# Row maxima of an attention kernel: first pairs of head chunks of all tiles ahead of the second pairs, with a semaphore of their own for the query rows

## The chip, the cores and the metric

The kernel runs on one core of a Trainium2 chip. The time is the device time of one execution in microseconds (us), and the number compared is the median of several executions. The kernel before took 897.8 us (median of 3 runs, 896.42 to 897.82). One further execution was recorded by the hardware profiler: it took 898.47 us, with a span of 896.6 us in the profile.

A core has five engines with queues of their own: TensorE (PE) multiplies matrices, VectorE (DVE) and ScalarE (ACT) work on elements, GpSimd (POOL) too, and SyncE (SP) issues DMAs. They wait for each other by semaphores only.

## The reference, cut to what matters

One block of cross-attention and one quantised feed-forward block, each added to its input. `x` is 2 x 2048 tokens of 512 channels, the context has 154 keys per batch, and there are 16 heads of 32 channels.

```python
def attention(x, context, mask, Wq, Wkv, Wproj, bproj):      # x is layer-normed
    q = (x @ Wq).reshape(B, N, 16, 32).transpose(0, 2, 1, 3)
    k, v = split(context @ Wkv)                               # 16 heads each
    attn = einsum('bhnd,bhmd->bhnm', q, k) * 32 ** -0.5
    attn = where(mask[:, None], -finfo.max, attn)
    attn = softmax over the 154 keys and one extra slot of score 0
    return (attn @ v).reshape(B, N, 512) @ Wproj + bproj

def ffn(x):                                                   # x is layer-normed
    h = layernorm(x, g, b)
    h = quant_int8(h, scale from the 0.995 quantile of |h|) @ ternary(w1).T
    h = gelu(h)
    return quant_int8(h, scale from the 0.995 quantile of |h|) @ ternary(w2).T

x = x + attention(layernorm(x), ...)
x = x + ffn(layernorm(x))
```

## The kernel before, in words

The 4096 tokens are 32 tiles of 128, in 8 groups of 4 tiles (`GT = 4`). The first phase, some 550 us of the span, is attention: `group(g, ...)` on PE, `turn(g, ...)` on DVE and POOL, one after the other for g = 0 to 7. Groups 0 and 7 are written out, groups 1 to 6 come from loops. Then come the first quantile, the hidden layer, the second quantile and the output layer, which the change does not touch.

The order of work on an engine is the order in which it is written; nothing is rescheduled. For a group g from 1 on PE does this, in this order:

1. Row maxima (`scores_for_max`, L1589). The heads are 4 chunks of 4 heads. A unit is one tile and one pair of chunks: four mask products (L1607) write a quad (4 of the 8 PSUM banks), then eight products of query rows and keys (L1612) are added. DVE reduces the quad to 8 maxima per token (L1117). There are 8 units; they alternate between `quad0` and `quad1`, and from the third on each waits for the reduction that frees its quad (`dve_max`). The second unit waits for the projected sums of tiles 0 and 1 of group g-1 (`dve_x1`, L1099 on DVE), since their products stand in banks of `quad1`.
2. The output projections of tiles 2 and 3 of group g-1 (`project`, L1577), with the transposes of the maxima (L1711) between them.
3. For each of the four chunks: masks (L1628 for four banks, L1633 for the fifth), scores with the maxima taken in (L1637, L1640), later the sums and weighted values (`weigh_chunk`, L1649 to L1661). The first chunk waits for tiles 2 and 3 of `dve_x1` ahead of the mask products of banks 2 and 3, and for the maxima's way through DVE and two small DMAs (L400, semaphore `mst_in`) ahead of L1637.
4. The queries of group g+1 (`project_q`, L1683): chunks 0 and 1, then chunks 2 and 3.
5. The output projections of tiles 0 and 1 of group g (L1577). Then group g+1 begins.

The query rows `qst` of group g+1 are put together while step 4 and 5 run. ACT reads each chunk out of PSUM (L730, `act_q`), DVE makes its low part (L1105, `dve_ql`), and from there they go in two ways: by 20 DMAs on SP's queue (`stack_q`, L393, all counted by `qst_in`), and by 12 copies on ACT (L735, `act_qst`), which are all for chunks 2 and 3. The 20 DMAs stand in five parts of four; the first three parts are all that chunks 0 and 1 need.

The wait that starts a group stands in `group`, L1698: it asks for all 20 DMAs and all 12 copies. POOL meanwhile makes the weights ternary (L574, L576), from `dve_x1` of tile 1 on, and goes on with L547, L548, L581 and L540 once the maxima are out (`dve_mt`).

Of the kernel before, what the change touches and what calls it, by code (L numbers as in the profile page):

```python
# [14 lines left out]
GT = 4  # L15
# [99 lines left out]
def build(nc, x, ctx_in, mask, wq, wkv, wproj, bproj, ln_g, ln_b, w1, w2, c_mats, c_f32, c_bits, out):  # L115
# [12 lines left out]
    with ctx:  # L128
# [207 lines left out]
        def max_unit(k, first):  # L336

            return (k % GT, k // GT, quads[(k + 1) % 2]) if first else (k // 2, k % 2, quads[k % 2])

# [15 lines left out]
        def _(sp):  # L355
# [29 lines left out]
            def stack_q(g):  # L385
# [4 lines left out]
                for rows, c0, c1, part, ready in parts:  # L390
                    sp.wait_ge(S[ready], CC * g + c1)
                    for i in range(HPC):
                        sp.dma_start(qst[D * rows:D * (rows + 1), HPC * c0 + i:HPC * c1:HPC, :],  # L393
                                     part[D * i:D * (i + 1), c0:c1, :]).then_inc(S["qst_in"], 16)

# [1141 lines left out]
        def _(pe):  # L1537
# [51 lines left out]
            def scores_for_max(g, b, first):  # L1589


                for k in range(2 * GT):
                    t, cp, quad = max_unit(k, first)
                    if first and k % GT == 0:

                        pe.wait_ge(S["qst_in" if cp else "qst_in0"], 16 * HPC * 2)
                        pe.wait_ge(S["dve_qst"], 2 * HPC * (cp + 1))
                        pe.wait_ge(S["act_qst"], HPC + 2 * HPC * (cp + 1))
                    if k == 1:
                        if first:  # L1600
# [16 lines left out]
            def scores_chunk(g, b, c, first=False):  # L1617

                if c == 0:
                    pe.wait_ge(S["ld_maskT"], 32 * (g + 1))  # L1620
                for i in range(HPC):
                    if c:
                        pe.wait_ge(S["act_exp"], 20 * g + 5 * (c - 1) + i + 1)
                    elif first:
                        pe.wait_ge(S[("dve_v", "act_v", "dve_mt", "act_v")[i]], 2 if i == 3 else 1)
                    elif i >= 2:
                        pe.wait_ge(S["dve_x1"], GT * (g - 1) + i + 1)
                    mm(bank[i], neg_id, maskT[:, 0:GW], start=True, stop=True)  # L1628
                if c:
                    pe.wait_ge(S["act_exp"], 20 * g + 5 * c)  # L1630
                elif first:
                    pe.wait_ge(S["dve_kT"], CC + 1)
                mm(bank[4], rep, maskT[:, GW:2 * GW], start=True, stop=True)  # L1633
                if c == 0:
# [62 lines left out]
            def group(g, b, first=False, last=False):  # L1697
                if not first:  # L1698
                    pe.wait_ge(S["qst_in"], 16 * HPC * (5 * g + 2))
                    pe.wait_ge(S["act_qst"], 3 * HPC * g + 5 * HPC)  # L1700
                scores_for_max(g, b, first)
# [247 lines left out]
```

## Time and profile before

| | us |
|---|---|
| median of 3 runs | 897.8 |
| lowest, highest | 896.42, 897.82 |
| the profiled execution | 898.47 |
| its span in the profile | 896.6 |
| PE busy | 770.3 (86%) |
| DVE busy | 726.1 (81%) |
| ACT busy | 538.6 (60%) |
| POOL busy | 272.3 (30%) |
| mean DMA rate | 144 GB/s |

The profile's page has the busy time of each engine, and a chain: the work that ended last, followed back at each step to what released it. The timeline of an engine lists its instructions in order of time, merged where equal ones follow each other, and in brackets how long the engine had been idle before and what ended that. An idle time of an engine costs the kernel something only where that engine is in the chain.

### The profile page before, as it was taken

The numbers are of one execution on the slowest core, as the hardware profiler recorded it, in microseconds if no ns is written. First come the engines' busy times: TensorE is split into PE (matmuls) and PEld (weight loads), VectorE is DVE, ScalarE is ACT, GpSimd is POOL, SyncE is SP. The second block draws the span as 40 slices with busy tenths as digits, with TensorE's granted clock in tenths as the row PEclk, the third lists the DMA queues.
The fourth block names the chain that finished last, engine by engine and source line by source line (L and its number), as shares of the span: only waits on it lengthen the run. The fifth ranks groups of instructions, "written<-read, shape, count | busy, mean of one in ns | idle before, by whom it ended". The sixth has DMA issues, their size and how long they took to land.

```text
span 896.6 us, 14180 instructions
## 1 busy us (share of the span) xinstructions
PE 770.3 (86%) x4539; PEld 368.0 (41%) x4582; DVE 726.1 (81%) x1746; ACT 538.6 (60%) x737; POOL 272.3 (30%) x222
## 2 busy tenths in 40 slices
PE   5689989989999999899899985059999905999998
PEld 4353353353453443533534422024444403555554
DVE  7668868779789788787797769859999986888885
ACT  3876437527635553465274265147889766888883
POOL 0223257175274464571752527000011100000000
PEclk9899999999999999999999998559999955999999
DMA  9996203213231231032132302727676006389992
GB/s 278 340 366 184 47 19 128 60 45 98 53 109 31 50 126 41 24 126 59 42 101 53 112 8 74 151 72 289 262 302 265 16 1 236 117 306 360 364 362 86
DMA packets 89642, 129.19 MB, mean 144 GB/s; under 512 B 41933, under 2 KB 61261, under 8 KB 84481
## 3 DMA queue, kind: packets, MB, share of 16 engines
q1 hardware_dynamic: 84896, 113.61, 38.6%
q10 hardware_dynamic: 4705, 15.07, 4.7%
q8 instruction: 22, 0.36, 0.2%
q14 instruction: 19, 0.16, 0.1%
HBM read 65.39 MB, written 47.45 MB: 126 GB/s over the span
## 4 chain that ended last, share of the span: by engine, by line
PE 55%; DVE 25%; issue 7%; ACT 6%; SPq 3%; DMA 2%; DVEq 0%; POOL 0%; ACTq 0%; POOLq 0%
PE quad L1909 12%; DVE mid L1413 10%; DVE m_max L1117 6%; PE quad L1683 6%; PE quad L1577 5%; PE quad L1652 3%; PE quad L1899 3%; ACT qst L735 3%; PE quad L1657 3%; PE quad L1649 3%; PE quad L1637 3%; PE quad L1661 3%; SPq L393 3%; PE quad L1628 3%; PE quad L1586 2%
## 5 line engine op out<-in xcount | busy, mean ns | idle before, releaser
L711 ACT ACTIVATE wmix<-quad 128x512 f32<-128x512 f32 x160 | 82.5, 632 | 137.7 <-PE quad L1637 137.2
L1909 PE MATMUL quad<-wmix,piece 128*128 128x512 bf16 x496 | 113.9, 383 | 1.0 <-issue 0.2
L1830 PE MATMUL quad<-wmix,stage 128*128 128x512 bf16 x501 | 112.9, 383 | 2.2 <-issue 1.5
L1117 DVE TENSOR_REDUCE m_max<-quad 128x8 f32<-128x1240 f32 x64 | 89.7, 1447 | 16.9 <-PE quad L1612 16.7
L562 POOL TENSOR_TENSOR stage<-late,stage 128x512 f16<-128x512 f32 x32 | 45.8, 1432 | 154.1 <-DVE stage L1140 154.1
L1577 PE MATMUL quad<-wmix,stage 128*128 128x512 f16 x384 | 88.4, 385 | 3.8 <-POOL stage L562 2.5
L1683 PE MATMUL quad<-stage,wmix 128*128 128x512 f16 x336 | 74.9, 379 | 0.0
L1830 PEld LDWEIGHTS quad<-wmix,stage 128*128 128x128 bf16 (+1 forms) x512 | 49.4, 99 | 60.1 <-issue 4.1
L1909 PEld LDWEIGHTS quad<-wmix,piece 128*128 128x128 bf16 x512 | 49.4, 99 | 54.5 <-issue 2.6
L1607 PE MATMUL quad<-mask_b,mats 128*128 128x310 bf16 x256 | 47.0, 307 | 28.7 <-DVE m_max L1117 10.1
L972 ACT COPY piece<-quad 128x2048 bf16<-128x2048 bf16 x32 | 59.7, 1864 | 17.9 <-PE quad L1899 17.9
L1577 PEld LDWEIGHTS quad<-wmix,stage 128*128 128x128 f16 x384 | 36.6, 99 | 48.6 <-issue 4.8
L730 ACT ACTIVATE stage<-quad 128x512 f16<-128x512 f32 x28 | 16.6, 593 | 60.8 <-PE quad L1683 60.8
L735 ACT COPY qst<-stage 32x512 f16<-32x512 f16 x84 | 51.7, 616 | 2.1
L1683 PEld LDWEIGHTS quad<-stage,wmix 128*128 128x128 f16 x336 | 31.7, 98 | 48.1 <-issue 11.7
L958 ACT ACTIVATE stage<-stage,small 128x2048 f32<-128x2048 f32 x24 | 48.1, 2005 | 5.0 <-DMA stage<-z_spill 4.6
L1612 PE MATMUL quad<-kst,qst 96*128 96x155 f16 x512 | 46.2, 234 | 0.0
L1413 DVE MAX8 mid<-qst 128x8 f32<-128x128 f32 x192 | 38.5, 280 | 9.5 <-issue 9.5
L574 POOL TENSOR_SCALAR piece<-piece,small 128x1024 bf16<-128x1024 f32 x16 | 45.8, 2872 | 0.0
L576 POOL TENSOR_SCALAR piece<-piece,small 128x1024 f32<-128x1024 f32 x16 | 45.4, 2852 | 0.0
L540 POOL TENSOR_TENSOR xs<-xs,bp_bc 128x512 f32 (+1 forms) x32 | 39.8, 1275 | 15.1 <-issue 15.1
L1105 DVE SCALAR_TENSOR_TENSOR stage<-quad,stage 128x512 f16<-128x512 f32 x32 | 21.4, 688 | 27.7 <-ACT stage L730 25.8
(278 smaller groups left out, 1540.2 us busy)
## 6 DMA issues: line engine op xcount, KB each, us to landing
stage<-z_spill SPq DMA_DIRECT2D x24, 1024.0 KB, 7.7
z_spill<-qst SPq DMA_DIRECT2D x24, 512.0 KB, 2.9
z_spill<-piece SPq DMA_DIRECT2D x18, 512.0 KB, 2.6
xs<-in_w ACTq DMA_DIRECT2D x8, 1024.0 KB, 10.1
piece<-in_w SPq DMA_DIRECT2D x16, 512.0 KB, 5.4
x_spill<-xs SPq DMA_DIRECT2D x8, 1024.0 KB, 3.9
qst<-x_spill SPq DMA_DIRECT2D x32, 256.0 KB, 7.8
out<-qst SPq DMA_DIRECT2D x32, 256.0 KB, 7.4
```

Source lines behind the costliest of these rows:

```text
L711: nc.scalar.activation(PT[:, c % 2, i, :], bank[i], ACT.Exp, scale=SCALE)\
L735: nc.scalar.copy(qst[D * n:D * (n + 1), HPC * c + i, :], qT_h[D * i:D * (i + 1), c, :]).then_inc(S["act_qst"], 1)
L958: nc.scalar.activation(v, v, ACT.Gelu, scale=c_gelu).then_inc(S["act_g2"], 1)
L972: nc.scalar.copy(q2T[:, k % 2, :, :], q2T_bank(k % 2)).then_inc(S["act_q2"], 1)
L1117: nc.vector.tensor_reduce(m_maxv[:, t, :, 2 * cp:2 * cp + 2], src.rearrange("p i (c m) -> p i c m", c=2), AX, ALU.max)\
L1413: last = nc.vector.max(eights2[:, n * 8:n * 8 + 8], src[:, SEG * e:SEG * (e + 1)])
L1577: last = mm(bank[P_BANK[t]], ao[:, c, t * P:(t + 1) * P], w[:, c, :], start=c == n == 0, stop=c == CC - 1 and n == 2)
L1607: mm(quad[:, i * GW:i * GW + 2 * SLOTS], neg_id, mask_bv[:, t:t + 1, 0:SLOTS].broadcast_to([P, 2, SLOTS]), start=True, stop=True)
L1612: last = mm(quad[:, i * GW + cc * SLOTS:i * GW + (cc + 1) * SLOTS], qst[0:QK, h, t * P:(t + 1) * P], kst[0:QK, b, h, 0:SLOTS], start=False ...
L1683: end = mm(bank[c], w[:, k, c * P:(c + 1) * P], xt[:, k, :], start=k == n == 0, stop=k == CC - 1 and n == 2)
L1830: last = mm(dst[:, n * GW:(n + 1) * GW], hqT[:, k, bass.ds(P * t, P)], w1T[:, k, j * P:(j + per_bank) * P], start=k == 0, stop=k == CC - 1)
L1909: last = mm(bank[4 + k % 4], q2T[:, k % 2, j, :], w2T[:, j, :], start=j == 0, stop=j == JT - 1)
```

## The change

```diff
         def max_unit(k, first):
 
-            return (k % GT, k // GT, quads[(k + 1) % 2]) if first else (k // 2, k % 2, quads[k % 2])
+            return k % GT, k // GT, quads[(k + 1) % 2 if first else k % 2]
 
@@ stack_q
                     for i in range(HPC):
                         sp.dma_start(qst[D * rows:D * (rows + 1), HPC * c0 + i:HPC * c1:HPC, :],
-                                     part[D * i:D * (i + 1), c0:c1, :]).then_inc(S["qst_in"], 16)
+                                     part[D * i:D * (i + 1), c0:c1, :])\
+                            .then_inc(S["qst_in" if c0 else "qst_in0"], 16)
 
@@ scores_for_max
                         pe.wait_ge(S["qst_in" if cp else "qst_in0"], 16 * HPC * 2)
                         pe.wait_ge(S["dve_qst"], 2 * HPC * (cp + 1))
                         pe.wait_ge(S["act_qst"], HPC + 2 * HPC * (cp + 1))
+                    elif k == 0:
+
+                        pe.wait_ge(S["qst_in0"], 16 * HPC * (3 * g + 2))
+                        pe.wait_ge(S["dve_ql"], CC * (g + 1))
+                    elif k == GT:
+                        pe.wait_ge(S["qst_in"], 16 * HPC * (2 * g + 2))
+                        pe.wait_ge(S["act_qst"], 3 * HPC * g + 5 * HPC)
                     if k == 1:
@@ scores_chunk
+                def mask_rest():
+                    mm(bank[4], rep, maskT[:, GW:2 * GW], start=True, stop=True)
+
                 for i in range(HPC):
                     if c:
                         pe.wait_ge(S["act_exp"], 20 * g + 5 * (c - 1) + i + 1)
                     elif first:
                         pe.wait_ge(S[("dve_v", "act_v", "dve_mt", "act_v")[i]], 2 if i == 3 else 1)
                     elif i >= 2:
+                        if i == 3:
+                            mask_rest()
                         pe.wait_ge(S["dve_x1"], GT * (g - 1) + i + 1)
                     mm(bank[i], neg_id, maskT[:, 0:GW], start=True, stop=True)
                 if c:
                     pe.wait_ge(S["act_exp"], 20 * g + 5 * c)
+                    mask_rest()
                 elif first:
                     pe.wait_ge(S["dve_kT"], CC + 1)
-                mm(bank[4], rep, maskT[:, GW:2 * GW], start=True, stop=True)
+                    mask_rest()
@@ group
             def group(g, b, first=False, last=False):
-                if not first:
-                    pe.wait_ge(S["qst_in"], 16 * HPC * (5 * g + 2))
-                    pe.wait_ge(S["act_qst"], 3 * HPC * g + 5 * HPC)
                 scores_for_max(g, b, first)
```

In groups 1 to 7 the 8 units now take the first pair of chunks of tiles 0 to 3, then the second pair of tiles 0 to 3, as group 0 did before. The DMAs of the first three parts of `stack_q` count on `qst_in0`, those of the last two on `qst_in`. The wait at the head of the group is split: the first unit waits for the first three parts and for the four low parts (`dve_ql`, after which banks 0 to 3 have been read), the fifth unit for the rest of the DMAs and for ACT's copies. In the first chunk of scores the fifth bank's mask product is issued ahead of the wait for tile 3. Group 0 is as it was.

PE at the head of a group, the first two units, before (`kst` are the key rows, `mats` constants, `mask_b` the mask of the group):

```order
L1700 ISA [waits qst_in]
L1607 MATMUL quad0<-mask_b,mats 128x310 [waits act_qst]
L1607 MATMUL quad0<-mask_b,mats 128x310 x3
L1612 MATMUL quad0<-kst,qst 128x155 x8
L1603 ISA
L1607 MATMUL quad1<-mask_b,mats 128x310 [waits dve_x1]
```

PE at the same place now:

```order
L1603 ISA [waits qst_in0]
L1615 MATMUL quad0<-mask_b,mats 128x310 [waits dve_ql]
L1615 MATMUL quad0<-mask_b,mats 128x310 x3
L1620 MATMUL quad0<-kst,qst 128x155 x8
L1611 ISA
L1615 MATMUL quad1<-mask_b,mats 128x310 [waits dve_x1]
```

The matrix products are the same in number and size; the two waits ahead of the first are for other semaphores. PE at the fifth unit, before:

```order
L1607 MATMUL quad1<-mask_b,mats 128x310 x3
L1612 MATMUL quad1<-kst,qst 128x155 x8
L1605 REGISTER_ALU
L1607 MATMUL quad0<-mask_b,mats 128x310 [waits dve_max]
L1607 MATMUL quad0<-mask_b,mats 128x310 x3
```

PE at the fifth unit now:

```order
L1620 MATMUL quad1<-kst,qst 128x155 x8
L1605 ISA
L1606 ISA [waits qst_in]
L1613 REGISTER_ALU [waits act_qst]
L1615 MATMUL quad0<-mask_b,mats 128x310 [waits dve_max]
L1615 MATMUL quad0<-mask_b,mats 128x310 x3
```

The waits that stood at the head of the group stand here, with two more instructions that are no matrix products. PE at the masks of the first chunk of scores, before (`maskT` is the transposed mask; the product into `quad1` is the fifth bank's):

```order
L1628 MATMUL quad0<-maskT,mats 128x512 [waits dve_x1]
L1627 REGISTER_ALU
L1628 MATMUL quad0<-maskT,mats 128x512 [waits dve_x1]
L1633 MATMUL quad1<-maskT,mats 128x512
L1637 MATMUL quad0<-qst,kst 128x512 [waits mst_in]
```

PE at the same place now:

```order
L1641 MATMUL quad0<-maskT,mats 128x512 [waits dve_x1]
L1630 MATMUL quad1<-maskT,mats 128x512
L1640 REGISTER_ALU
L1641 MATMUL quad0<-maskT,mats 128x512 [waits dve_x1]
L1651 MATMUL quad0<-qst,kst 128x512 [waits mst_in]
```

The fifth bank's product has moved ahead of the second of the two waits.

## Rows read from the trace of the kernel before

**Rows 1.** The page: the busy times, the chain by line.

```profile
PE 770.3 (86%) x4539; PEld 368.0 (41%) x4582; DVE 726.1 (81%) x1746; ACT 538.6 (60%) x737; POOL 272.3 (30%) x222
...
PE quad L1909 12%; DVE mid L1413 10%; DVE m_max L1117 6%; PE quad L1683 6%; PE quad L1577 5%; PE quad L1652 3%; PE quad L1899 3%; ACT qst L735 3%; PE quad L1657 3%; PE quad L1649 3%; PE quad L1637 3%; PE quad L1661 3%; SPq L393 3%; PE quad L1628 3%; PE quad L1586 2%
```

**Rows 2.** Timeline of PE, group 3: start us, us, instruction, [idle before <- releaser].

```profile
236.28 5.34 PE L1577 MATMUL quad<-wmix,stage 128*128 128x512 f16 x24
242.73 0.70 PE L1607 MATMUL quad<-mask_b,mats 128*128 128x310 bf16 x4 [1.10 <-ACT qst L735]
...
243.81 0.69 PE L1607 MATMUL quad<-mask_b,mats 128*128 128x310 bf16 x4
...
248.31 0.70 PE L1607 MATMUL quad<-mask_b,mats 128*128 128x310 bf16 x4 [0.19 <-DVE m_max L1117]
...
253.90 2.76 PE L1577 MATMUL quad<-wmix,stage 128*128 128x512 f16 x12 [0.19 <-DVE m_max L1117]
...
259.74 0.59 PE L1628 MATMUL quad<-maskT,mats 128*128 128x512 bf16 x2
260.65 0.39 PE L1628 MATMUL quad<-maskT,mats 128*128 128x512 bf16 x1 [0.32 <-DVE xs L1099]
260.87 0.38 PE L1633 MATMUL quad<-maskT,mats 128*128 128x512 bf16 x1
261.09 1.03 PE L1637 MATMUL quad<-qst,kst 98*128 98x512 f16 x4
```

**Rows 3.** Timeline of ACT, the same group's query rows.

```profile
237.58 5.09 ACT L735 COPY qst<-stage 32x512 f16<-32x512 f16 x8
```

**Rows 4.** Timeline of DVE, the same group.

```profile
237.58 0.69 DVE L1105 SCALAR_TENSOR_TENSOR stage<-quad,stage 128x512 f16<-128x512 f32 x1 [2.37 <-ACT stage L730]
...
241.46 1.29 DVE L1099 SCALAR_TENSOR_TENSOR xs<-quad,xs 128x512 f32 x2
244.01 11.19 DVE L1117 TENSOR_REDUCE m_max<-quad 128x8 f32<-128x1240 f32 x8 [1.26 <-PE quad L1612]
255.23 0.20 DVE L1121 TENSOR_SCALAR m_neg<-m_max 128x64 f32<-128x64 f32 x1
...
255.69 0.22 DVE L1123 TENSOR_TENSOR m_col<-m_neg,m_col 128x64 f16<-128x64 f32 x1
```

**Rows 5.** Timeline of SP's queue, the same group.

```profile
227.91 12.95 SPq L393 DMA_DIRECT2D qst<-stage  x20
257.93 1.20 SPq L400 DMA_DIRECT2D qst<-mT  x2
```

**Rows 6.** Timeline of PE, the first unit of groups 1, 2 and 7.

```profile
118.74 0.70 PE L1607 MATMUL quad<-mask_b,mats 128*128 128x310 bf16 x4 [1.62 <-DMA qst<-stage]
...
181.05 0.70 PE L1607 MATMUL quad<-mask_b,mats 128*128 128x310 bf16 x4 [1.74 <-DMA qst<-stage]
...
489.53 0.69 PE L1607 MATMUL quad<-mask_b,mats 128*128 128x310 bf16 x4 [1.19 <-ACT qst L735]
```

**Rows 7.** Timeline of DVE, the first reductions of group 2.

```profile
182.33 4.24 DVE L1117 TENSOR_REDUCE m_max<-quad 128x8 f32<-128x1240 f32 x3 [1.90 <-PE quad L1612]
```

**Rows 8.** Line L400, the maxima's DMAs, all 16; and PE's L1637 in group 7.

```profile
DMA to landing us min/median/max: 2.1/2.2/7.2
...
508.42 1.04 PE L1637 MATMUL quad<-qst,kst 98*128 98x512 f16 x4 [0.49 <-DMA qst<-mT]
```

**Rows 9.** Timeline of POOL, group 3.

```profile
248.71 5.66 POOL L576 TENSOR_SCALAR piece<-piece,small 128x1024 f32<-128x1024 f32 x2
258.07 0.19 POOL L547 TENSOR_TENSOR small<-small 128x1 f32<-128x1 f32 x1 [3.71 <-DVE mT L1128]
...
263.05 4.98 POOL L540 TENSOR_TENSOR xs<-xs,bp_bc 128x512 f32 x4
```

**Rows 10.** Timeline of DVE, two equal small operations of group 3.

```profile
265.62 1.20 DVE L1011 TENSOR_TENSOR nt<-rboth 128x4 f32<-128x4 f32 x1
...
268.29 0.16 DVE L1011 TENSOR_TENSOR nt<-rboth 128x4 f32<-128x4 f32 x1
```

## The prediction, made before the changed kernel was run

> **What bounds the kernel now.** I read the page first, then the chain in order of time, then the timelines of PE, ACT, DVE and SP over one change of groups. The page [rows 1] shows that no engine is full over the whole span (PE 86%, DVE 81%), so the answer hangs on stages. Its chain by line names what this change can touch: the reductions L1117 with 6% of the span, ACT's copies of query rows L735 with 3%, and SP's issues L393 with 3%. The last two should make the reader stop: copies and issues are in the chain only where the multiplying engine stands still for them.
>
> Where that is, PE's timeline shows. In group 3 the last projection of the group before is 236.28 to 241.6, and the first mask product of the new group starts at 242.73, after 1.10 us of idle time that ACT's L735 ended [rows 2]. ACT's last eight copies are 237.58 to 242.67 [rows 3]. So PE waits for copies of chunks 2 and 3, and the first units could do with chunks 0 and 1. Groups 4, 5 and 6 repeat this row with 1.10, 1.10 and 1.11 us. Groups 1, 2 and 7 stood for 1.62 and 1.74 us, there ended by the last DMA of the query rows, and for 1.19 us [rows 6]. The sum over seven groups is 1.62 + 1.74 + 3 x 1.10 (groups 3 to 5) + 1.11 + 1.19 = 8.96 us.
>
> Behind its start the group is one chain. DVE takes the eight reductions without a gap, 11.19 us [rows 4], PE goes on at 253.90 when the seventh is done, and stands still once more, 0.32 us before the mask product of bank 3, for the sum of tile 3 [rows 2]. From 261.09 on PE is hardly ever idle until the next group's head. So what the start of a group gains, its end gains too.
>
> **The change part by part.** All against the profiled execution: 898.47 us, a span of 896.6 us and 1.9 us around it. It lies 0.67 us above the median of 897.8 us; the prediction is given at the median.
>
> *The wait at the head, split.* The first unit now needs three things. The first 12 of the 20 DMAs: the 20 issues take 12.95 us from 227.91 [rows 5], so the twelfth starts at 227.91 + 11 x 0.65 = 235.1; with the 2.2 us to landing that is the median of other small DMAs into the same rows it is there at 237.3, and with their longest, 7.2 us, at 242.3 [rows 8], which would keep 0.7 us of one group's gain. The four low parts: the last is done at 237.58 + 0.69 = 238.3 [rows 4]. And PE itself, free at 241.6. PE is last, so the idle 1.10 us goes whole.
>
> *What is late next.* Two things stand close. DVE must have finished the sums L1099 before it reduces: 241.46 + 1.29 = 242.75 [rows 4]. The first unit, from its start to the reduction, took 244.01 - 242.73 = 1.28 us, so now it is ready at 241.63 + 1.28 = 242.91, 0.16 us behind DVE. DVE was idle for 1.26 us there [rows 4] and can give 1.10. In group 2 it was idle for 1.90 us [rows 7] against 1.74. And the second unit waits for those same sums: 242.75 and some 0.05 us, so 242.80, where PE alone would be ready at 241.63 + (243.81 - 242.73) = 242.71. It starts 0.09 us later than it might, is ready at 244.08, and DVE wants it at 242.91 + 11.19 / 8 = 244.31. Nothing lost. I take 8.96 us; the bounds are 8.96 and, if a hidden 0.16 us were lost in each, 8.96 - 7 x 0.16 = 7.8.
>
> *The waits moved to the fifth unit.* It starts now at 248.31 - 1.10 = 247.21. ACT's copies are done at 242.67, 4.5 us before. In group 1 the last DMA landed just before 118.74; the fifth unit there comes 5.58 us after the first (248.31 - 242.73), so at 118.74 - 1.62 + 5.58 = 122.7, 4 us of cover. Queued behind this wait on PE are the rest of the maxima and the group; if the cover were gone, all of it would be late one for one. The extra instructions at the fifth unit (a wait on its own and one more register instruction) run on PE's sequencer, while the array still works on the fourth unit or stands for 0.19 us until its quad is free [rows 2]. The trace before has no row for them at such a place; bounds are 0, and the 0.19 us that PE had to spare there, doubled, since reductions follow each other without slack: 7 x 0.2 = 1.4 us. They could not gain. I take 0.
>
> *The order of units.* Same products, same quads in turn, same reductions; only which columns of `qst` and which places of the maxima differ. 0.
>
> *The fifth bank's mask product.* Before, it stood between 260.87 and 261.09, behind the wait for tile 3: 0.22 us [rows 2]. Now it runs in the 0.32 us gap ahead of that wait: the three mask products before it end at 260.33, it ends at 260.55, the sum at 260.60 frees bank 3 as before, and L1637 could start at 260.87. The other thing L1637 waits for is the second DMA of the maxima: the two issues take 1.20 us from 257.93, so the second starts at 258.53 and lands 2.2 us later [rows 5, 8], 260.73. That is 0.14 us early, so all 0.22 us is gained in groups 1 to 6. In group 7 that DMA was late already (0.49 us of idle time [rows 8]), and there the gain is 0. Sum 6 x 0.22 = 1.3 us, bounds 0 (landings that are later by 0.36 us) and 1.3, as the gap holds no more.
>
> *SP.* `stack_q` issues the same 20 DMAs in the same order; another semaphore costs no issue. 0.
>
> *POOL and ACT.* POOL's L572 to L576 start after the sums L1099 at 242.75, as before, and end at 254.37 [rows 9]; POOL then stood still for 3.71 us until the maxima were out, so 1.10 us less of that hurts nobody. But the end of the reductions now moves up to it: they ended at 255.20 with L1121 at 255.23, and will end at 254.10, with POOL busy until 254.37. What two such neighbours can do to each other: one small DVE operation takes 1.20 us while POOL runs L540 (263.05 to 268.03 [rows 9]) and the same takes 0.16 us behind it [rows 10]. So L1121 may wait until 254.37, 0.24 us in groups where the shift is 1.1. L1123 then ends at 255.91 - 1.10 + 0.24 = 255.05, and PE needs it after its projection, at 253.90 - 1.10 + 2.7 = 255.5. Hidden by 0.45 us; without that cover it would be 6 x 0.24 = 1.4 us.
>
> The SBUF page of the Trainium skill ("SBUF — State Buffer", section "SBUF: two separate sides") says that VectorE and GpSimd share one pair of ports as an exclusive lock, held for the whole instruction, and that the loser blocks fully. The two durations just named agree with that. By this rule the wait is at most what is left of POOL's running instruction; the rival C below is the same mechanism at its worst.
>
> Sum: 8.96 + 1.3 = 10.3 us. The profiled execution would be 898.47 - 10.3 = 888.2 us, and the median 897.8 - 10.3 = 887.5 us.
>
> **The rivals.**
>
> A. The gain is there, but the small terms go wrong: the sequencer's extra instructions cost up to 1.4 us, the hidden 0.16 us count (1.1 us), the mask product brings nothing (1.3 us). For it: at the reductions PE and DVE are matched to tenths of a us, PE's idle time is 0.19 us per two units. Against it: everything named has finished earlier by the trace. 887.5 + 1.4 + 1.1 + 1.3 = 891.3 us at the worst, 889.3 us in the middle.
>
> B. The gain is given back within the group, because some other engine bounds it: no change, 897.8 us. For it: DVE is busy 81% of the span. Against it: DVE was idle for 2.37 us right before L1105 in each group [rows 4], so it follows PE there, and PE has hardly a gap in a group. For the whole 1.3 us per group to go, DVE's remaining slack would have to be less than it shows.
>
> C. Slower. DVE's L1121 comes to a locked POOL while the last L576 (5.66 / 2 = 2.83 us) has just begun, and waits for it whole: the maxima are late by 2.83 us less the 0.45 + 0.24 us of cover, 2.1 us, against 1.3 us won, 0.8 us per group, and the time is 897.8 + 7 x 0.8 = 903.4 us. It decides from the point where the reductions end more than 2.0 us before POOL does (0.7 us of cover and 1.3 us of gain). By the rows they end 0.27 us before. It would take reductions that shift by 1.7 us more than PE does, or a longer L576.
>
> D. The change doesn't do what it says: the first unit still waits, since `dve_ql` or the DMAs of chunks 0 and 1 come as late as the copies. Only the mask product is left, 896.5 us. Against it: they are there at 238.3 and 237.3, and PE is free at 241.6.
>
> **How the numbers follow.** Forecast as worked out: 66%. A: 25%. B: 3%. C: 3%. D: 3%. A measurement of this kernel can tell about 0.2% (1.8 us) from no change. The forecast, A and nearly all between them lie 6 us or more below 897.8 us, and count as faster, 91%; with a part of C's and B's chance that is only a partial loss, faster is 0.93. B and most of D are within 0.2%: 0.04. C: 0.03. The range: low end from the forecast and the runs' own spread (897.8 - 896.42 = 1.4 us, and 0.5 us if the late DMA of group 7 has no delay this time), 887.5 - 1.9 = 885.6; high end 891.3, A at its worst. It leaves out B, C and D and little of the forecast.
>
> **What would show it right or wrong.** In PE's timeline the first mask product of groups 1 to 7 stands with no idle time before it, and DVE's idle time before the first reduction is 0.15 to 0.5 us in place of 1.26 to 2.1. L735 and L393 leave the chain. The fifth unit keeps its 0.19 us released by L1117; if it shows a releaser DMA or L735, the cover was gone. The distance from the sum of tile 3 (L1099) to L1637 shrinks by 0.22 us in groups 1 to 6, and if a releaser `qst<-mT` appears there, the DMA took the gain. L1121 or L1122 may show up to 0.3 us more than 0.20, without PE waiting for L1711. The distance from one group's first unit to the next one's falls by 1.3 us in groups 3 to 6. Wrong would be: a fall of less than 1.0 us, or any PE gap over 0.3 us before L1711.

## The result, and the profile after

The changed kernel takes 885.45 us (median of 4 runs, 884.3 to 885.93) beside 897.46 us for the kernel before (4 runs, 896.42 to 897.82: the three of the section above and one more). The ratio is 0.9866, with a 95% interval of 0.9846 to 0.9885. The gain is 12.0 us where 10.3 were forecast: faster, by the mechanism that was named, and by 1.7 us more than forecast. The time lies 0.15 us under the low end of the range, 885.6. The profiled execution went from 898.47 to 885.93 us, its span from 896.6 to 884.1, so there are 12.5 us to find between the two traces.

The page of the changed kernel, to be laid beside [rows 1] (span; busy time and instructions of each engine; the chain by engine and by line):

```profile
span 884.1 us, 14187 instructions
...
PE 770.7 (87%) x4539; PEld 369.5 (42%) x4582; DVE 727.3 (82%) x1746; ACT 538.1 (61%) x737; POOL 272.3 (31%) x222
...
PE 63%; DVE 25%; issue 6%; ACT 3%; DMA 1%; DVEq 0%; POOL 0%; ACTq 0%; POOLq 0%
PE quad L1920 13%; DVE mid L1414 10%; PE quad L1578 9%; PE quad L1697 8%; DVE m_max L1118 5%; PE quad L1666 4%; PE quad L1671 3%; PE quad L1663 3%; PE quad L1675 3%; PE quad L1910 3%; PE quad L1651 3%; PE quad L1641 3%; PE quad L1615 2%; PE quad L1587 2%; PE quad L1620 2%
```

ACT's copies of query rows and SP's issues of their DMAs have left the chain. The projections L1578 now stand in it with 9%, where L1577 had 5%: the chain now runs through PE's projections, where it ran through the copies and issues beside them. Lines have moved by a few: L1607 is now L1615 (mask product of a unit), L1612 is L1620 (its score products), L1628 and L1633 are L1641 and L1630 (mask products in `scores_chunk`), L1637 is L1651, L1711 is L1722, and DVE's L1099, L1117, L1121 to L1123 are one higher.

The same stretch of PE's timeline in the changed kernel, group 3, for [rows 2] (start us, us, instruction, idle time before it and its releaser):

```profile
231.94 5.34 PE L1578 MATMUL quad<-wmix,stage 128*128 128x512 f16 x24
...
237.12 0.69 PE L1615 MATMUL quad<-mask_b,mats 128*128 128x310 bf16 x4
237.65 0.70 PE L1620 MATMUL quad<-kst,qst 96*128 96x155 f16 x8
...
238.46 0.70 PE L1615 MATMUL quad<-mask_b,mats 128*128 128x310 bf16 x4
...
242.69 0.70 PE L1615 MATMUL quad<-mask_b,mats 128*128 128x310 bf16 x4 [0.19 <-DVE m_max L1118]
...
248.27 2.76 PE L1578 MATMUL quad<-wmix,stage 128*128 128x512 f16 x12 [0.19 <-DVE m_max L1118]
250.97 0.40 PE L1722 MATMUL quad<-mats,m_col 128*32 128x128 f16 x4
...
254.54 0.38 PE L1630 MATMUL quad<-maskT,mats 128*128 128x512 bf16 x1
255.02 0.39 PE L1641 MATMUL quad<-maskT,mats 128*128 128x512 bf16 x1
255.25 1.03 PE L1651 MATMUL quad<-qst,kst 98*128 98x512 f16 x4
```

Three things are to be seen. The first unit (237.12) has no idle time before it, in this and in every other group. The fifth unit (242.69) shows the same 0.19 us released by the reduction as before, so neither the DMAs nor ACT hold it. And L1651 starts 18.13 us after the first unit, where it was 18.37.

The row to look at twice is the first one. The 24 products L1578 start at 231.94 and are recorded with 5.34 us, which ends at 237.28. Yet the next product starts at 237.12. This overlap of 0.16 us is what the forecast mis-sized, and the section on why comes back to it.

DVE in the same group of the changed kernel, for [rows 4]:

```profile
237.11 1.29 DVE L1100 SCALAR_TENSOR_TENSOR xs<-quad,xs 128x512 f32 x2
238.39 11.18 DVE L1118 TENSOR_REDUCE m_max<-quad 128x8 f32<-128x1240 f32 x8
249.61 0.47 DVE L1122 TENSOR_SCALAR m_neg<-m_max 128x64 f32<-128x64 f32 x1
250.10 0.20 DVE L1123 CAST m_col<-m_neg 128x64 f16<-128x64 f32 x1
250.33 0.23 DVE L1124 TENSOR_TENSOR m_col<-m_neg,m_col 128x64 f16<-128x64 f32 x1
```

The idle 1.26 us before the first reduction is gone whole: it starts at 238.39, as the sums end (237.11 + 1.29 = 238.40). L1122 takes 0.47 us where it took 0.20.

Where the time came from, between the two profiled executions. The distance from one group's first unit to the next one's was 61.67 or 61.68 us in groups 3 to 6 and is 60.18 or 60.19 now. In us:

```
stretch                                   before    after    gained
start to the first unit of group 1        118.74    116.75     1.99
first unit of group 1 to that of group 7  370.79    361.10     9.69
first unit of group 7 to the end          407.07    406.25     0.82
span                                      896.6     884.1     12.5
```

### The profile page after: what moved, and what is told of

Its sections match the earlier page's. It is cut to its first block, busy times and chain, and to the rows that moved or that the text cites. A ratio compares the mean times of both kernels' runs of the same rounds, so it can differ in the third digit from the quotient of the medians.

```text
span 884.1 us, 14187 instructions
## 1 busy us (share of the span) xinstructions
PE 770.7 (87%) x4539; PEld 369.5 (42%) x4582; DVE 727.3 (82%) x1746; ACT 538.1 (61%) x737; POOL 272.3 (31%) x222
## 4 chain that ended last, share of the span: by engine, by line
PE 63%; DVE 25%; issue 6%; ACT 3%; DMA 1%; DVEq 0%; POOL 0%; ACTq 0%; POOLq 0%
PE quad L1920 13%; DVE mid L1414 10%; PE quad L1578 9%; PE quad L1697 8%; DVE m_max L1118 5%; PE quad L1666 4%; PE quad L1671 3%; PE quad L1663 3%; PE quad L1675 3%; PE quad L1910 3%; PE quad L1651 3%; PE quad L1641 3%; PE quad L1615 2%; PE quad L1587 2%; PE quad L1620 2%
## 5 line engine op out<-in xcount | busy, mean ns | idle before, releaser
L1578 PE MATMUL quad<-wmix,stage 128*128 128x512 f16 x384 | 88.4, 385 | 3.8 <-POOL stage L563 2.5
L1615 PE MATMUL quad<-mask_b,mats 128*128 128x310 bf16 x256 | 48.1, 313 | 18.0 <-DVE m_max L1118 7.8
L1578 PEld LDWEIGHTS quad<-wmix,stage 128*128 128x128 f16 x384 | 36.5, 99 | 48.6 <-issue 4.8
L1620 PE MATMUL quad<-kst,qst 96*128 96x155 f16 x512 | 47.4, 237 | 0.0
L577 POOL TENSOR_SCALAR piece<-piece,small 128x1024 f32<-128x1024 f32 x16 | 45.5, 2852 | 0.0
```

What stands on the lines that cost most here:

```text
L1578: last = mm(bank[P_BANK[t]], ao[:, c, t * P:(t + 1) * P], w[:, c, :], start=c == n == 0, stop=c == CC - 1 and n == 2)
L1615: mm(quad[:, i * GW:i * GW + 2 * SLOTS], neg_id, mask_bv[:, t:t + 1, 0:SLOTS].broadcast_to([P, 2, SLOTS]), start=True, stop=True)
L1620: last = mm(quad[:, i * GW + cc * SLOTS:i * GW + (cc + 1) * SLOTS], qst[0:QK, h, t * P:(t + 1) * P], kst[0:QK, b, h, 0:SLOTS], start=False ...
```

## The experiments

All of them are told by distances in their traces beside their times, since one program's own times differ by some two microseconds (the changed one took 884.3 to 886.3 us), and a difference of a few tenths a group is not to be had from times. Nor is the stretch ahead of group 1 the same each time: its first unit starts at 116.75 us in the changed kernel, and at 115.38 and 115.90 us in two kernels below that differ from it only later. A ratio is given as measured; it need not be the quotient of the two medians beside it, and the two differ by up to 0.12% here, some 1 us.

### The same kernel once more

No edit. It tells what of the 12.5 us belongs to the program.

> The changed kernel itself once more, in more rounds, beside the kernel before on the same chip. Theory 1: the difference is 7 x (1.27 us of real wait, or more in groups 1 and 2) + 7 x 0.22 us of mask product + up to 0.8 us from the second DMA of the maxima in group 7, 11.5 to 12.4 us, a ratio of 0.9862 to 0.9872. Rival (the 12.0 us of the first comparison were partly the chance of four runs, the step of 10.3 us was right): 10.3 us, ratio 0.9885.

Measured: 884.99 us (884.7 to 886.31, 4 runs), ratio 0.9872 [0.9858, 0.9886] to a kernel before of 896.75 us. The ratio is at the upper end of what was expected of it (the smaller gain), and its interval just takes in the rival's 0.9885, so the times alone don't decide; the traces do. The distances of groups 1 to 7 are 60.18 and 60.19 us again, 1.49 us less than before, where the rows' idle times and the product would make 1.10 + 0.22 = 1.32. In group 7, SP and PE in this second execution of the changed kernel:

```profile
493.03 1.74 SPq L401 DMA_DIRECT2D qst<-mT  x2
...
496.38 1.04 PE L1651 MATMUL quad<-qst,kst 98*128 98x512 f16 x4 [0.23 <-DMA qst<-mT]
```

And in the first execution of the same program:

```profile
492.99 1.34 SPq L401 DMA_DIRECT2D qst<-mT  x2
...
495.96 1.03 PE L1651 MATMUL quad<-qst,kst 98*128 98x512 f16 x4
```

Two issues of the same program took 1.74 us the one time and 1.34 the other, and once PE waited 0.23 us for it and once not. So how late the DMA of group 7 is differs between executions of one program. In the kernel before PE's wait for it was 0.49 us [rows 8].

### All waits back at the first unit

```
                     elif k == 0:
                         pe.wait_ge(S["qst_in0"], 16 * HPC * (3 * g + 2))
                         pe.wait_ge(S["dve_ql"], CC * (g + 1))
-                    elif k == GT:
                         pe.wait_ge(S["qst_in"], 16 * HPC * (2 * g + 2))
                         pe.wait_ge(S["act_qst"], 3 * HPC * g + 5 * HPC)
```

The order of units, the second semaphore and the early mask product stay.

> The changed kernel with the split of the head's wait undone: the new order of units and the mask product stay, but the first unit again waits for all 20 DMAs and all 12 copies. Theory 1 (the gain is the wait, and the idle time in the rows is 0.16 us too small each time): the order alone is worth nothing, so PE stands before the first unit for 1.1 us in groups 3 to 7 and 1.6 to 1.8 in groups 1 and 2 by the rows, but the distance from group 3's first unit to group 4's is 61.46 us, that is 1.26 to 1.28 more than the 60.18 of the changed kernel, and the time is 10.1 us above it: 895.5 us. Theory 2 (the rows' idle time is exact, and the rest of the gain comes from the order of the units): the distance is 60.18 + 1.10 = 61.28 us or less, and the time 894.4 us or less.

Measured: 894.81 us (893.62 to 897.07), ratio 0.9993 [0.9984, 1.0003] to a kernel before of 896.1 us: nearly the whole gain is gone. PE and DVE of this kernel in group 3:

```profile
234.18 5.34 PE L1578 MATMUL quad<-wmix,stage 128*128 128x512 f16 x24
...
240.64 0.70 PE L1614 MATMUL quad<-mask_b,mats 128*128 128x310 bf16 x4 [1.11 <-ACT qst L736]
...
239.36 1.29 DVE L1100 SCALAR_TENSOR_TENSOR xs<-quad,xs 128x512 f32 x2
...
241.92 1.45 DVE L1118 TENSOR_REDUCE m_max<-quad 128x8 f32<-128x1240 f32 x1 [1.27 <-PE quad L1619]
```

The time lies between what the two theories gave (895.5, and 894.4 or less) and tells them apart poorly; the distances do it. The groups are 61.46 to 61.48 us apart (groups 2 to 6) where the changed kernel has 60.18 or 60.19. So the wait costs 1.28 or 1.29 us a group, while the row before the first unit shows 1.11. PE's own starts say why: 240.64 - 234.18 = 6.46 us from the projection to the unit, against 237.12 - 231.94 = 5.18 without a wait, 1.28 more. The idle time counts from the recorded end of the products (5.34 us), but the next one can start 0.16 us ahead of that. DVE's row, 1.27, has the true size.

### One wait at a time at the head

In the first kernel the DMAs of all chunks are waited for at the first unit, and ACT's copies at the fifth:

```
                     elif k == 0:
                         pe.wait_ge(S["qst_in0"], 16 * HPC * (3 * g + 2))
                         pe.wait_ge(S["dve_ql"], CC * (g + 1))
+                        pe.wait_ge(S["qst_in"], 16 * HPC * (2 * g + 2))
                     elif k == GT:
-                        pe.wait_ge(S["qst_in"], 16 * HPC * (2 * g + 2))
                         pe.wait_ge(S["act_qst"], 3 * HPC * g + 5 * HPC)
```

> The changed kernel, with the wait for all 20 DMAs back at the head of the group, the one for ScalarE's copies left at the fifth unit. Theory 1: the last DMA lands 0.4 to 0.5 us before the last copy in groups 3 to 7 (some 0.7 us after PE is free), so the first unit waits 0.5 to 0.8 us there, released by the DMA, and 1.4 to 1.7 us in groups 1 and 2. Distance from first unit to first unit in groups 3 to 6: 60.7 to 61.0 us. Rival (the copies alone are what the head waited for in groups 3 to 7): 60.18 us there.

In the second it is the other way round, the line on `act_qst` at the first unit and the one on `qst_in` at the fifth:

> The changed kernel, with the wait for all 12 of ScalarE's copies back at the head, the one for the last 8 DMAs left at the fifth unit. Theory 1: 1.11 us of idle time by the rows before the first unit in every group, 1 and 2 included, and 61.47 us from first unit to first unit everywhere, as with both waits at the head from group 2 on. Rival (the copies are no more in the way than the DMAs): 61.0 us or less.

Measured, one run of each: 892.39 and 892.43 us beside 895.17 for the kernel before. The first unit with the DMAs at the head (group 3):

```profile
234.57 5.34 PE L1578 MATMUL quad<-wmix,stage 128*128 128x512 f16 x24
...
240.63 0.70 PE L1615 MATMUL quad<-mask_b,mats 128*128 128x310 bf16 x4 [0.72 <-DMA qst<-stage]
```

And with the copies at the head (group 1):

```profile
116.42 0.70 PE L1615 MATMUL quad<-mask_b,mats 128*128 128x310 bf16 x4 [1.11 <-ACT qst L736]
```

The two waits lay one behind the other. Without the copies the DMAs would still have held PE, 0.72 or 0.73 us in groups 3 to 6 and 1.57 in group 2. Without the DMAs the copies would have held it 1.11 us in groups 1 to 6 (and 1.20 in group 7). The excess over the row is again the same: groups with an idle 0.72 or 0.73 are 61.07 to 61.09 us apart, 0.90 more than 60.18 (61.0 at most was expected), and groups with 1.11 are 61.46 to 61.47 apart, 1.28 more. Group 2 with its 1.57 is 61.94 us behind group 1, 1.76 more. So the overlap is 0.17 to 0.19 us, whatever the wait and whoever ends it. That both had to be moved is also shown: either alone keeps a stand of about a microsecond.

### Only the semaphore

The kernel before, with the DMAs of chunks 0 and 1 counted on the new semaphore and all waits at the head of the group:

```
+                            .then_inc(S["qst_in" if c0 else "qst_in0"], 16)
...
                 if not first:
-                    pe.wait_ge(S["qst_in"], 16 * HPC * (5 * g + 2))
+                    pe.wait_ge(S["qst_in0"], 16 * HPC * (3 * g + 2))
+                    pe.wait_ge(S["qst_in"], 16 * HPC * (2 * g + 2))
```

> The kernel before with only the semaphore split: the first three parts of the query rows' DMAs count on one, the last two on the other, and the head of the group waits for both as before; order of units and mask product as before. Theory 1: no change, 61.68 us from first unit to first unit, ratio 1.000. On the 0.5 us that PE waits for the maxima's second DMA in group 7 (its issue took 1.6 us in the kernel before and in the one with only the mask product moved, 0.7 us in the changed kernel and in the one with the head wait back): if it hangs on the DMAs' semaphores it takes 0.6 to 0.8 us here, if on the order of units 1.6 us.

Measured: 896.27 us, ratio 1.0 [0.9991, 1.0008]. Groups 3 to 7 follow each other at 61.67 to 61.76 us, with an idle 1.10 or 1.11 in groups 3 to 6, as before. The semaphore and one more wait cost nothing that can be seen. In group 7 nothing was late:

```profile
502.62 1.20 SPq L401 DMA_DIRECT2D qst<-mT  x2
```

That is what was expected if the slow issue hung on the semaphore. What it is worth is said below, when the kernel with the product alone is there to compare.

### Only the mask product, and all but the mask product

The kernel before, with the fifth bank's mask product ahead of the wait for tile 3:

```
                     elif i >= 2:
+                        if i == 3:
+                            mm(bank[4], rep, maskT[:, GW:2 * GW], start=True, stop=True)
                         pe.wait_ge(S["dve_x1"], GT * (g - 1) + i + 1)
...
-                mm(bank[4], rep, maskT[:, GW:2 * GW], start=True, stop=True)
+                if c or first:
+                    mm(bank[4], rep, maskT[:, GW:2 * GW], start=True, stop=True)
```

> The kernel before with only the mask product moved, order and head wait as before. Theory 1: 6 x 0.22 = 1.3 us in groups 1 to 6 (distance from first unit to first unit 61.46 us in place of 61.68), and in group 7 0 if the second issue of the maxima's DMAs takes 1.6 us again, up to 0.8 us more if it takes 0.6 us. Time 896.2 us, 895.4 us in the second case. Rival (the slow issue in group 7 of the kernel before hangs on the program, not on the moment): it is there again, 1.6 us, with L1637 waiting for the DMA.

The changed kernel with that product back behind the wait:

```
                     elif i >= 2:
-                        if i == 3:
-                            mask_rest()
                         pe.wait_ge(S["dve_x1"], GT * (g - 1) + i + 1)
...
-                elif first:
-                    pe.wait_ge(S["dve_kT"], CC + 1)
+                else:
+                    if first:
+                        pe.wait_ge(S["dve_kT"], CC + 1)
                     mask_rest()
```

> The changed kernel with the fifth bank's mask product put back behind the wait for tile 3, nothing else. Theory 1: 0.22 us per group, so the distance from first unit to first unit is 60.40 us in groups 3 to 6, group 7 loses 0.22 us too as long as its second DMA of the maxima is on time, and the time is 885.45 + 7 x 0.22 = 887.0 us. Rival (the mask product brings nothing because L1651 waits for the maxima's DMA anyway): distance 60.18 us, 885.4 us. Rival (it brings more than its own 0.22 us and is where the unforeseen 2 us come from): 60.6 us or more, 888 us or more.

Measured: the product alone gives 895.3 us, ratio 0.9992 [0.9982, 1.0003], too little for times to tell. Without it the changed kernel takes 886.05 us, ratio 0.99 [0.9883, 0.9916], where 887.0 was expected; the kernel before, too, took 1.4 us less beside it than in the first comparison. The traces tell it: the groups are 61.46 or 61.47 us apart with the product alone (61.67 or 61.68 before), and 60.39 to 60.41 with all but the product (60.18 or 60.19 with it). That is 0.21 to 0.22 us a group from either side. L1637 comes 18.15 us after the first unit with the product alone, 18.35 with all else, 18.37 in the kernel before, 18.13 in the changed one. PE with the product back in its place, group 3:

```profile
254.09 0.39 PE L1639 MATMUL quad<-maskT,mats 128*128 128x512 bf16 x1 [0.32 <-DVE xs L1100]
...
254.53 1.03 PE L1650 MATMUL quad<-qst,kst 98*128 98x512 f16 x4
```

The 0.32 us of [rows 2] are back. The two parts of the change add up, and neither touches the other: 1.28 and 0.22 make the 1.49 us between 61.68 and 60.19.

Group 7 of the kernel with the product alone, SP's issues of the maxima and PE:

```profile
500.16 2.35 SPq L400 DMA_DIRECT2D qst<-mT  x2
...
504.14 1.04 PE L1640 MATMUL quad<-qst,kst 98*128 98x512 f16 x4 [0.85 <-DMA qst<-mT]
```

The same place of the kernel before:

```profile
504.59 2.21 SPq L400 DMA_DIRECT2D qst<-mT  x2
```

Here the late DMA hid the product's gain and more, as the rival to the expectation had it. Whether the change has a part in it stays open. The two kernels whose 20 DMAs all count on one semaphore have 2.21 and 2.35 us; in the ten traces with the semaphore split the same two issues take 1.20 to 1.74 us, and only one of these ten (1.74) shows a wait. So the split may help, though one trace a kernel can't tell that from chance, and 1.34 beside 1.74 us for one program shows that chance has a part. Nor does it hang on the semaphore alone: in groups 1 to 6, which come from loops, the two issues take 1.20 us in all twelve traces, with either semaphore. Only in groups 0 and 7, which are written out, do they vary, from 1.17 to 2.35 us. Why was not tried.

The kernel with the product alone also tells what the order of units brings: with all waits at the head and the product early, its groups are 61.46 or 61.47 us apart in the old order of units and 61.46 to 61.48 in the new one (the kernel with all waits back). The order alone is worth nothing; it only makes room for the waits.

### POOL's end behind the reductions

The forecast had let DVE's small operations wait for POOL's L576. To move POOL's end behind the reductions, an operation on spare bytes goes ahead of POOL's big ones:

```
+        spare = sb("spare", 352, u8)[:, :]
...
+                nc.gpsimd.tensor_scalar(spare, g_bc[:, 0:352], neg_half_gam[:, 0:1], None, ALU.is_lt)
```

> The changed kernel with one more GpSimd operation of some 1 us (352 columns compared into a spare buffer, result unused) ahead of the ternary operations of each group, so that the last of them runs from 1.4 us before the end of the reductions to 1.4 us behind it. Theory C of the prediction (the small vector operation behind the reductions stands until GpSimd's running operation ends): L1122 takes some 1.5 to 1.7 us in place of 0.47, the transposes of the maxima on PE wait 0.7 to 1.0 us in each of seven groups, and the time is 885.45 + 7 x 0.85 = 891.4 us (890 to 893). Rival (the 0.27 us more of L1122 in the changed kernel are something else, the two engines do not exclude each other here): L1122 takes 0.2 to 0.5 us, no wait on PE, 885.4 us.

And a smaller one of 64 bytes for 352:

> As the run with one more GpSimd operation, but with 64 columns in it (some 0.35 us), so that L1122 comes 2.0 to 2.1 us into GpSimd's last ternary operation of 2.84 us, in place of 1.3 us (352 columns, L1122 unhindered) and 2.4 us (changed kernel, L1122 held for 0.27 us). If a vector operation is held only in the last third of GpSimd's operation: L1122 or its equivalent takes 0.7 to 0.9 us, until GpSimd's operation ends, and the transposes of the maxima wait 0 to 0.3 us. If it is held for a fixed 0.27 us, or at random: 0.2 to 0.5 us. Time within 1 us of the changed kernel by either.

Measured: 886.82 us (886.53 to 887.3), ratio 0.9908 [0.9891, 0.9924] with the long one; the loss of some 6 us did not come. (The time is 1.4 to 1.8 us above the changed kernel's two medians, which were taken at other times; of that the trace shows 0.30 us, in group 1, and where the rest lies it does not tell.) The groups are 60.18 or 60.19 us apart as without it, but for group 1 with 60.48. DVE and POOL of this kernel in group 3:

```profile
249.80 0.20 DVE L1124 TENSOR_SCALAR m_neg<-m_max 128x64 f32<-128x64 f32 x1
250.03 0.20 DVE L1125 CAST m_col<-m_neg 128x64 f16<-128x64 f32 x1
250.26 0.23 DVE L1126 TENSOR_TENSOR m_col<-m_neg,m_col 128x64 f16<-128x64 f32 x1
...
245.70 5.67 POOL L579 TENSOR_SCALAR piece<-piece,small 128x1024 f32<-128x1024 f32 x2
```

POOL's second operation starts at 248.53 and ends at 251.37. DVE's three start 1.27, 1.50 and 1.73 us into it and take 0.20, 0.20 and 0.23 us, as if POOL were not there. In group 1 of the same kernel it is otherwise, and PE waits for it:

```profile
129.37 1.12 DVE L1125 CAST m_col<-m_neg 128x64 f16<-128x64 f32 x1
...
130.80 0.40 PE L1724 MATMUL quad<-mats,m_col 128*32 128x128 f16 x4 [0.23 <-DVE m_col L1126]
```

There POOL's last operation runs from 127.60 to 130.44. The cast starts 1.77 us into it and ends when POOL does.

The short one, one run, 885.02 us, puts POOL's end closer behind. DVE and POOL in its group 3:

```profile
248.38 0.87 DVE L1124 TENSOR_SCALAR m_neg<-m_max 128x64 f32<-128x64 f32 x1
...
243.54 5.66 POOL L579 TENSOR_SCALAR piece<-piece,small 128x1024 f32<-128x1024 f32 x2
```

DVE starts 2.01 us into POOL's last operation and is held until that ends at 249.20. From group 2 on the groups are 60.23 or 60.24 us apart, 0.05 more than without. So here too PE's last projection hides nearly all of it.

So one POOL operation of the same recorded length lets DVE through early and holds it late. In group 7 of the kernel with the long one DVE's third operation starts 1.79 us into POOL's and is free:

```profile
491.07 0.23 DVE L1126 TENSOR_TENSOR m_col<-m_neg,m_col 128x64 f16<-128x64 f32 x1
...
489.28 2.84 POOL L579 TENSOR_SCALAR piece<-piece,small 128x1024 f32<-128x1024 f32 x1
```

For the first two of DVE's operations the border thus lies between 1.56 us (the latest start that was free) and 1.77 us (the earliest that was held); for the third it lies later, or there is none. Not all POOL operations are like this one: while L540 ran, DVE's L1011 was held from its start at 265.62, some 0.1 us into a POOL operation, for 1.20 us [rows 9, 10]. Nor is it shown that POOL was at work from the recorded start of its operation on; the profile's spans on POOL are rough.

### A version that beats both

What was left in the group's start is the 0.32 us for the sum of tile 3, of which the mask product fills 0.22. A transpose of the next group's first tile, which PE does later anyway, is put in there too, in groups 1 to 6:

```
                         if i == 3:
                             mask_rest()
+                            if between:
+                                between()
                         pe.wait_ge(S["dve_x1"], GT * (g - 1) + i + 1)
...
+                def early():
+                    pe.wait_ge(S["dve_mt"], g + 1)
+                    transpose_xn(g + 1, 0)
...
-                    for t in range(3):
+                    for t in range(1 if early_xn else 0, 3):
                         transpose_xn(g + 1, t)
```

> The changed kernel with one further move: in groups 1 to 6 the transposes of the next group's first tile are issued behind the fifth bank's mask product, ahead of the wait for tile 3, where PE still stands for some 0.26 us. Theory 1 (in the first chunk PE is the bound, its standing time is all that can be gained): L1651's successor starts 0.2 us later than now, but the later transposes are shorter by 0.49 us, so the distance from first unit to first unit falls from 60.18 to 59.9 or 59.95 us, 1.4 to 1.7 us in all, 883.8 us. Rival (ScalarE, which starts its exponentials 0.2 to 0.4 us later, then bounds the second chunk): the distance stays at 60.2 us or rises to 60.4, 885.5 to 887 us.

Measured: 883.26 us (882.87 to 883.76, 4 runs), ratio 0.9856 [0.9841, 0.987] to the kernel before and 1.7 us under the changed kernel on the same chip (884.99). The groups are 59.90 to 59.92 us apart, 0.27 less than 60.18, and 6 x 0.27 = 1.6 us. PE of this kernel, group 3:

```profile
253.15 0.38 PE L1630 MATMUL quad<-maskT,mats 128*128 128x512 bf16 x1
253.36 0.60 PE L1587 MATMUL quad<-f32s,stage 128*128 128x128 f32 x4
253.80 0.38 PE L1643 MATMUL quad<-maskT,mats 128*128 128x512 bf16 x1
254.01 1.03 PE L1653 MATMUL quad<-qst,kst 98*128 98x512 f16 x4
```

The transposes L1587 take 0.44 us from start to start, and they fill the time between bank 4's mask product (L1630) and bank 3's (L1643), so that no wait for tile 3 is left there.

## Why the forecast was right and where it was not

**The head wait.** The mechanism holds: all seven stands are gone, and putting the waits back brings them back. The term "8.96" for it was mis-sized, and this is the step that failed. It summed PE's idle times, and each of them is some 0.17 us less than the wait costs. The measured cost is 1.28 us a group where the row says 1.11, so the term is 8.96 + 7 x 0.17 = 10.15 us. The page itself says that the ends of matmuls are modelled; the forecast took the end of the projections in [rows 2] as the moment from which PE was free, though DVE's 1.26 us in [rows 4] stood beside PE's 1.10 and were the better measure. The forecast even used that 1.26, but only as slack ("and can give 1.10"), and called 8.96 an upper bound where it was the lower one.

**What is late next.** "0.16 us behind DVE" fell by the same error: the first unit is ready 0.16 us earlier than reckoned, about when DVE's sums end. The reduction starts as they end, with no idle time where 0.15 to 0.5 us were expected. A further gain at the head would now have to come from DVE's sums as well. The second unit waits for them, 1.34 us after the first (238.46 against 237.12) instead of 1.08, and this costs nothing, as was worked out.

**The fifth unit, the order, SP.** All three cost nothing, as taken. The 0.19 us stayed with the reduction as its releaser, and the kernel with the semaphore alone is even with the one before.

**The mask product.** 0.22 us in each of groups 1 to 6, 1.3 us: right, and shown from both sides.

**Group 7.** The forecast gave it nothing for the product, since the DMA of the maxima was late there. From its first unit L1637 came 18.89 us later before and 18.11 now, 0.78 us gained. In the kernel with only the semaphore, where the DMA was in time, the distance is 18.23 us, so 0.66 of the 0.78 are the late DMA (its row says 0.49, again 0.17 too little) and the rest the product. The forecast had named this as 0.5 us at the range's low end. Taking the lateness as fixed was wrong: the same two issues took 2.21 us before, and 1.34 and 1.74 in two executions of the changed kernel. Whether the split semaphore or only chance made the difference stays open, and so does what makes an issue slow.

**POOL beside DVE.** L1121, now L1122, took 0.27 us more, where 0.24 was worked out. It ended at 250.08 as POOL did (250.03), and PE's projection hid it, as expected. The amount of the cover was right; the mechanism behind rival C, a wait for the whole of POOL's operation, was not. The Trainium skill ("SBUF — State Buffer", section "SBUF: two separate sides") says that the lock is held for the whole instruction and that the loser blocks fully. The traces agree for L540 [rows 9, 10], and for L577 and L579 in the last part of the operation only (0.47, 0.87 and 1.12 us until its end); DVE ran unhindered at 1.27 to 1.96 us into an operation recorded with 2.83 us. Here the measurement decides. With the long operation in front the rule would have held L1124 from 249.80 until 251.37, 1.57 us less the cover of about half a us in every group, and five of six such distances stayed at 60.18 or 60.19 us.

**The sum.** 8.96 + 7 x 0.17 = 10.15 for the head, 1.3 for the mask product, 0.8 for group 7, together 12.3 us. The remaining 0.2 us of 12.5 lies ahead of group 1's first unit (1.99 us gained there, of which 1.62 + 0.17 is its own wait); between kernels that are the same up to there this start differs by more, 115.38 to 116.75 us. Repaired by the one term of the head, the forecast would have been 897.8 - 11.5 = 886.3 us. Of the rivals, A pointed the wrong way with all three of its parts, B and D did not happen, and C's own point, reductions that end 2.0 us before POOL, was reached in no run; at 1.6 us, in the kernel with the longer POOL, its mechanism had no price in six of seven groups.

## What to carry to other kernels

When a stand of the multiplying engine is to be removed, don't take its length from the idle time on its own row: compare the distance from start to start with that of a place where the same products are followed without a wait, or read the idle time of the engine behind it. One wait for several things is worth splitting where its first users need only the early ones, but all that come late must move: here the DMAs alone or the copies alone would have kept 0.9 or 1.3 us of stand. A late transfer that shows in one of seven groups should be looked for in a second execution before it is taken as fixed, and both outcomes belong in the range.

## What was not expected of the hardware

A run of 24 products of 512 columns is recorded with 5.34 us, and the next product starts 5.18 us after its start; an idle time before a matmul is thus some 0.17 us too small here (0.72 shown and 0.90 paid, 1.11 shown and 1.28 paid). Short runs of products show the same: L1615 is recorded with 0.69 us and L1620 starts 0.53 us after its start.

Small VectorE operations that started up to 1.56 us into a GpSimd operation recorded with 2.83 us were not held, and two kinds of them that started from 1.77 us on were held until its end. Whether this depends on the position in the operation, on the kind of VectorE operation, or on GpSimd's recorded start being too early was not tried.

SP's issue of two small DMAs from one SBUF tile to another took 1.20 us in each of groups 1 to 6 of twelve traces, but between 1.20 and 2.35 us in group 7, which is written out, and there 1.34 and 1.74 us in two executions of one program.
